# Reading each bucket back in two halves, spread over six groups of a chunk

**Trace summary.** How to read it: one execution, slowest core, us unless ns; L and a number is a source line. 1 busy time by engine, 2 the same in 40 slices (tenths; PEclk the granted TensorE clock), 3 DMA queues, 4 the chain that set the end, 5 groups by cost and what they waited for, 6 DMA issues and landing times. The chain is left out here.

```text
span 7257.2 us, 153131 instructions
## 1 busy us (share of the span) xinstructions
PE 6525.6 (90%) x40083; PEld 4773.2 (66%) x40083; DVE 5007.4 (69%) x19601; ACT 2430.7 (33%) x4587; POOL 4860.6 (67%) x4852
## 2 busy tenths in 40 slices
PE   3999999999998998889999999999999899998765
PEld 2666666666665666667777777777777777777633
DVE  8677777777776666666667676666666667666687
ACT  3565556656563222221112112111121111110154
POOL 3777777777775666667777777777777777773000
PEclk5999999999997666677889898988898889989877
DMA  5444444444443333334445444544544454545511
GB/s 174 140 131 126 136 122 136 122 136 129 128 136 113 103 103 99 102 97 135 142 140 145 129 144 144 147 140 130 143 144 141 120 152 144 148 140 189 163 57 38
DMA packets 557550, 944.47 MB, mean 130 GB/s; under 512 B 152813, under 2 KB 351722, under 8 KB 556938
## 3 DMA queue, kind: packets, MB, share of 16 engines
q1 hardware_dynamic: 378154, 574.21, 27.6%
q0 software_dynamic: 179296, 369.11, 16.1%
HBM read 576.33 MB, written 359.99 MB: 129 GB/s over the span
## 5 line engine op out<-in xcount | busy, mean ns | idle before, releaser
L1832 POOL DMA_INDIRECT sorted_rows<-p_out,p_sidx x3128 | 3186.4, 1019 | 1139.4 <-issue 917.1
L1210 POOL DMA_INDIRECT wgot<-y_parts,widx x1650 | 1594.2, 966 | 563.0 <-issue 502.9
L1292 PE MATMUL wdense_ps<-yb,wcounts 128*128 128x384 bf16 x8036 | 1652.8, 326 | 0.9 <-issue 0.9
L1440 ACT CAST wcounts<-wcounts_ps 128x686 bf16<-128x686 f32 x1476 | 1246.6, 845 | 870.3 <-PE wcounts_ps L1246 849.5
L1884 PE MATMUL p_back_ps<-p_back_hot,p_back 128*128 128x128 f32 x8000 | 1117.3, 299 | 37.6 <-DVE p_back_hot L2115 36.4
L1884 PEld LDWEIGHTS p_back_ps<-p_back_hot,p_back 128*128 128x128 f32 x8000 | 1027.5, 208 | 101.6 <-DVE p_back_hot L2115 46.2
L1292 PEld LDWEIGHTS wdense_ps<-yb,wcounts 128*128 128x128 bf16 x8036 | 786.5, 98 | 458.8 <-issue 2.4
L1868 PE MATMUL p_filt_ps<-p_wg,p_attr 64*128 64x128 f32 x6256 | 1066.8, 319 | 0.1
L1877 PE MATMUL p_values_ps<-p_window,p_hot 128*128 128x128 f32 x6256 | 1024.3, 316 | 9.8 <-ACT p_values L2265 7.8
L2080 DVE TENSOR_SCALAR p_hot<-p_ends_ps,p_wbase 128x512 f32<-128x512 f32 x782 | 585.3, 748 | 647.5 <-PE p_ends_ps L1860 622.5
L1868 PEld LDWEIGHTS p_filt_ps<-p_wg,p_attr 64*128 64x128 f32 x6256 | 896.4, 218 | 198.0 <-issue 196.2
(11 more groups left out here) (248 smaller groups left out, 6006.5 us busy)
## 6 DMA issues: line engine op xcount, KB each, us to landing
p_back<-sorted_rows SPq DMA_DIRECT2D x500, 516.0 KB
p_attr<-in_attr_t SPq DMA_DIRECT2D x782, 128.0 KB
sorted_rows<-zeros SPq DMA_DIRECT2D x39, 2515.5 KB
sorted_rows<-p_out,p_sidx POOLq DMA_INDIRECT x3128
wgot<-y_parts,widx POOLq DMA_INDIRECT x1650
p_rows<-rows_tab SPq DMA_DIRECT2D x782, 2.0 KB
y_parts<-yb SPq DMA_DIRECT2D x7, 1344.0 KB, 5.7
p_window_in<-v_tab SPq DMA_DIRECT2D x131, 64.0 KB
```

The source lines that it names most:

```text
L1210: pool.indirect_dma_start(out=got[:, par, t, :], out_offset=None, in_=y_parts, in_offset=bass.IndirectOffsetOnAxis(ap=idx[:, par, t:t + 1] ...
L1292: m = pe.matmul(sums_ps[:, par, 0:3 * P], counts[:, at, :], yb[:, at, :, :].rearrange("p n f -> p (n f)"), start=at == 0, stop=at == 2 * Y ...
L1440: act.copy(counts[:, half * YH:(half + 1) * YH, 2 * j * SPAN:(2 * j + 2) * SPAN].rearrange("p b (t d) -> p t b d", d=SPAN), counts_ps[:, b ...
L1832: pool.indirect_dma_start(out=sorted_rows, out_offset=bass.IndirectOffsetOnAxis(ap=sidx[:, g, k:k + 1], axis=0), in_=rows[:, g, k, :], in_ ...
```

**Starting point.**

- median of 3 runs: 7249.31 us (7243.51 to 7265.85)
- the profiled execution: 7259.29 us, span 7257.2 us
- TensorE (PE) busy: 6525.6 us, 90%
- VectorE (DVE) busy: 5007.4 us, 69%
- GpSimd (POOL) busy: 4860.6 us, 67%
- ScalarE (ACT) busy: 2430.7 us, 33%
- the scatters of this stage on GpSimd: 3128, busy 3186.4 us, 1019 ns each; idle before them 1139.4 us, of which 917.1 us "issue"
- loads of buckets: 500, 516.0 KB each
- mean TensorE clock: 0.874 of full speed

**Task.**

```python
x = _layernorm(x + _L0_gnn_ref(x, edge_index, edge_weight))
...
g = f_ij @ Wg.T                                  # per edge, 64 -> 128
msg = sp(x[idx_j] @ Wj.T + bj) * g               # idx_j = dst
u = u + jax.ops.segment_sum(msg, idx_i, num_segments=x.shape[0])   # idx_i = src, in random order
```

**Change tried.** Each `load_back` becomes two transfers, of rows 0 to 3 and rows 4 to 7 of each partition's eight. The first still waits for the slot; VectorE waits for both. The eight halves of a chunk go behind groups 2 (one), 3 (two), 4 (one) and 5 (two), and the last two, those of slot 3, behind groups 0 and 1 of the sync queue's next chunk. The order in which the engines use the slots is the same. The tail issues both halves of a bucket one after the other.

```diff
-                    def load_back(n, slot):
-
-                        sp.wait_ge(back_summed, n + 1)
-                        sp.sem_inc(sync_passed, 1)
-                        sp.dma_start(back[:, slot, :, :].rearrange("p j w -> p (j w)"),
-                                     sorted_rows[bass.ds(n * ROW_CAP, ROW_CAP), :].rearrange("(p j) w -> p (j w)", j=K)
+                    def load_back(n, slot, half):
+
+                        if half == 0:
+                            sp.wait_ge(back_summed, n + 1)
+                            sp.sem_inc(sync_passed, 1)
+                        part = slice(half * (K // 2), (half + 1) * (K // 2))
+                        sp.dma_start(back[:, slot, part, :],
+                                     sorted_rows[bass.ds(n * ROW_CAP, ROW_CAP), :].rearrange("(p j) w -> p j w", j=K
+                                                                                             )[:, part, :]
                                      ).then_inc(back_in[slot], 16)
...
-                    def chunk(c, region, first_back, groups, after):
+                    halves = [(slot, half) for slot in range(BACK) for half in range(2)]
+                    here = {2: halves[0:1], 3: halves[1:3], 4: halves[3:4], 5: halves[4:6]}
+                    behind = {0: halves[6:7], 1: halves[7:8]}
+
+                    def chunk(c, first_back, groups, rest=None):
+
                         load_window(c)
                         for g in range(groups):
                             load_group(c, g)
-                            if first_back is not None and g >= CG - BACK:
-                                load_back(first_back + (g - (CG - BACK)), g - (CG - BACK))
+                            if rest is not None:
+                                for slot, half in behind.get(g, ()):
+                                    load_back(rest + slot, slot, half)
+                            if first_back is not None:
+                                for slot, half in here.get(g, ()):
+                                    load_back(first_back + slot, slot, half)
...
-                        chunk(lo, r, None, CG, r)
+                        chunk(lo, None, CG, rest)
                         landed(r)
-                        with sp.Fori(lo + 1, hi - 1) as c:
-                            chunk(c, r, first_back(c), CG, r)
+                        chunk(lo + 1, first_back(lo + 1), CG)
+                        with sp.Fori(lo + 2, hi - 1) as c:
+                            chunk(c, first_back(c), CG, first_back(c) - BACK)
                         if r < REGIONS - 1:
-                            chunk(hi - 1, r, first_back(hi - 1), CG, r + 1)
+                            chunk(hi - 1, first_back(hi - 1), CG, first_back(hi - 2))
+                            rest = first_back(hi - 1)
                         else:
-                            chunk(hi - 1, r, None, LAST_GROUPS, None)
+                            chunk(hi - 1, None, LAST_GROUPS, first_back(hi - 2))
                     for k in range(BACK):
-                        load_back(TAIL + k, k)
+                        load_back(TAIL + k, k, 0)
+                        load_back(TAIL + k, k, 1)
...
-                        dve.wait_ge(back_in[k], loads * 16)
+                        dve.wait_ge(back_in[k], loads * 32)
```

More of the change, by code:

```diff
@@ L1793, in _ @@
                             for c in range(BLOCKS + 1, hi):
-                                chunk(c, r, None, CG, r if c < hi - 1 else r + 1)
+                                chunk(c, None, CG)
                             for name in ("x1_out", "xT_out", "u_out", "v_out"):
                                 sp.wait_ge(nd[name], BLOCKS * 16)
+                            rest = None
                             continue
-                        chunk(lo, r, None, CG, r)
+                        chunk(lo, None, CG, rest)
                         landed(r)
-                        with sp.Fori(lo + 1, hi - 1) as c:
-                            chunk(c, r, first_back(c), CG, r)
+                        chunk(lo + 1, first_back(lo + 1), CG)
+                        with sp.Fori(lo + 2, hi - 1) as c:
+                            chunk(c, first_back(c), CG, first_back(c) - BACK)
                         if r < REGIONS - 1:
-                            chunk(hi - 1, r, first_back(hi - 1), CG, r + 1)
+                            chunk(hi - 1, first_back(hi - 1), CG, first_back(hi - 2))
+                            rest = first_back(hi - 1)
                         else:
-                            chunk(hi - 1, r, None, LAST_GROUPS, None)
+                            chunk(hi - 1, None, LAST_GROUPS, first_back(hi - 2))
                     for k in range(BACK):
-                        load_back(TAIL + k, k)
+                        load_back(TAIL + k, k, 0)
+                        load_back(TAIL + k, k, 1)
                     landed(REGIONS)
@@ L1810, in _ @@
                         for k in range(BACK):
-                            load_back(i * BACK + (TAIL + BACK + k), k)
+                            load_back(i * BACK + (TAIL + BACK + k), k, 0)
+                            load_back(i * BACK + (TAIL + BACK + k), k, 1)
                 @block.gpsimd
```

**Outcome.** Run time stayed within half a per cent, down by 0.30%.

The changed kernel takes 7222.62 us (median of 6 runs, 7210.20 to 7232.37) against 7244.97 us for the kernel before (median of 6, 7240.28 to 7265.85): ratio 0.9970, 95% interval 0.9958 to 0.9981, or 22 us less.

A forecast was written before the change was run, and what follows sets the result against it. GpSimd's issue of scatters was taken to bound most of the edge stage. From 7249 us, 28 us less for smaller stalls, 0 and 2 us more gave 7223 us, range 7180 to 7268 us.

The forecast's parts named there:

- faster: Outcome for the whole kernel: it gets faster by the change, given a chance of 0.50.
- the cause behind the forecast gain: Edge stage: read-back loads of 516 KB lengthen scatters by about 70 us; smaller bursts take some 40% of that away.
- within 0.3%: Outcome for the whole kernel: its time stays within 0.3%, given a chance of 0.38.
- GpSimd sets the pace: Most of the edge stage: GpSimd always has scatters to issue, 1.332 us each, 1.27 us if undisturbed.
- The excess above it: Scatters of the edge stage: 0.06 us each on average, about 140 us, all that smoother traffic can win.
- TensorE and VectorE have slack: Edge stage: both engines have slack below GpSimd's pace; no size given.
- Half of the excess comes from the read-back loads: Edge stage: reads cost about 0.03 us per scatter, about 70 us, judged by a 1.30 us mean with almost no reading.
- The two long scatters that it pointed to: Edge stage: scatters of 1.97 and 1.64 us in groups that also read back a bucket of 516 KB.
- Smaller bursts shrink stalls by 40%, 28 us: Edge stage: if a stall grows faster than the burst, some 40% of 70 us goes, about 28 us.
- One more issue per bucket and shorter lead times cost nothing: Sync queue: about 0.4 us more per bucket on a mostly waiting queue; last half issued over 10 us before use.
- The strongest way named to a slower kernel: Halves move less well, stalls in all six groups: 0.015 us more per scatter, tail 15 us more, 7300 us; slower 0.12.

**Why the prediction came out right, and which step of it was wrong.**

The time came as forecast: 7223 us predicted, 7222.62 measured, and faster was the likeliest outcome named. The mechanism did not. That the two times agree so closely is luck twice over: the cause behind the forecast gain was the wrong one, and the forecast set out from 7249 us, the median of three runs, where six gave 7244.97, so 26 us were forecast and 22 measured. A gain of 0.31%, with 0.19 to 0.42% as its interval, also lies at the edge of the outcome "within 0.3%", and hardly tells the two apart.

The main cause: a scatter that starts on GpSimd while VectorE builds the one-hot matrices of the read-back (`p_back_hot`, a tensor_tensor with both inputs in SBUF, 1.23 us) is held until the build ends, and ends 0.85 us behind it. The hold comes from the build's second SBUF input. This cost 124.4 us of the 138.0 us by which the scatters of regions 1 to 4 exceeded 0.97 us each; in the changed kernel it costs 108.2 of 116.1 us, because its builds begin less often late in a scatter's cycle (69 of 399 instead of 93 begin 0.6 to 1.1 us behind a scatter's start, where they cost about 41 us instead of 63). That is 16 of the 22 us gained; 1 more is in collisions with a second, shorter instruction of VectorE, and some 4 us in plain scatters listed with 0.96 instead of 0.97 us, for which no cause was found. With the build's ramp (the numbers 0 to 127 that it compares with) in PSUM, so that it has one SBUF input, and all transfers as before, the kernel took 7127.76 us; with the change on top 7124.44 us. So without the collisions the change is worth about 3 us, within the spread of the runs.

Point by point:

- GpSimd sets the pace, and its floor is 1.27 us per scatter: right. The excess above it was put at about 140 us; regions 1 to 4 had 138, and with one SBUF input in the build the last scatter started 129 us earlier and the kernel took 127 us less.
- TensorE and VectorE have slack: right for their time. But VectorE's instructions, though off the critical path, were what lengthened those on it.
- Half of the excess comes from the read-back loads, since the mean is 1.30 us in a stretch with almost none: this step failed. The stretch of 30 us with little traffic (70 GB/s) held four of VectorE's builds, so it was no calm reference. Three of its scatters started in one of them and took 1.24, 1.27 and 1.30 us. Besides, 30 us divided by a whole number of scatters gives 1.30 us for 23 and 1.25 for 24, and 1.25 is below the floor. The busy time in the same row was the finer measure: 23.29 us for 23 scatters are 0.043 us over 0.97 each, against 0.057 in the whole stage, so that even by the prediction's own argument a quarter of the excess was left for the loads, not half. The two long scatters that it pointed to (1.97 and 1.64 us) stood in groups with a bucket's load because such groups also have a build: the load and the build of a bucket come in the same rhythm. With only an eighth of each bucket loaded, 102.0 of 138.0 us of excess stayed. One of the three scatters of the stretch and its build, from the timeline of before:

```profile
4926.08 1.23 DVE L2115 TENSOR_TENSOR p_back_hot<-iota_w,p_back 128x1024 f32<-128x1024 f32 x1
4926.88 1.27 POOL L1832 DMA_INDIRECT sorted_rows<-p_out,p_sidx  x1 [0.31 <-issue]
```

- Smaller bursts shrink stalls by 40%, 28 us: the mechanism isn't there; nothing in the trace gave the 40% either. The excess fell by 22 us, mainly because builds fell elsewhere in the scatters' cycle. That the size fits is chance: it was worked out from a cause that another kernel, with the ramp in PSUM, shows to be absent.
- One more issue per bucket and shorter lead times cost nothing: right. VectorE's waits for buckets in the tail went from 40.2 to 38.6 us, and none of note arose ahead of it.
- The strongest way named to a slower kernel, 7300 us by loads that move less well and stalls in all six groups, did not come.

What stays open is why just this change puts the builds in cheaper places. Splitting the loads without moving them gave 7237.39 us against 7254.87 beside it, moving whole buckets 7243.63, and both showed the excess of the full change (117.8 and 116.2 us). Landing times of the scatters, which VectorE awaits before it builds, are not the whole answer: in the changed kernel VectorE could go on 1.4 to 1.9 us behind the end of a group's last scatter (medians of the six groups) instead of 1.4 to 2.4 before, but where the loads were only split it was 1.5 to 2.5. Each excess is also that of one execution, and with whole buckets moved it was one of the two fastest of ten. It may be that the kernel before merely had a costly phase, and that many a small disturbance would have helped; a reduction of 0.69 us ahead of every build made it worse (excess 149.4 us, 7288.23 us, most of that from added work in the tail).

**What to carry to other kernels.**

When an engine that sets the pace has instructions of uneven length, lay the rows of every other engine beside the long ones before blaming the traffic: sort them by what was running when they started. Two causes that come in the same rhythm (here the load of a bucket and its build) can't be told apart by correlation; take one away. And a gain of 0.3% out of a changed phase may go again with the next edit, where the collision behind it was worth 1.8%: moving one input of VectorE's instruction to PSUM took 127 us, nearly six times the studied change.

**What the runs showed of the hardware.**

An indirect scatter of GpSimd that starts inside a tensor_tensor of VectorE with both inputs in SBUF ends 0.84 to 0.85 us behind that instruction's end, however much of it was left (it takes 1.97 us at 0.11 us in, 1.64 us at 0.44, 1.43 us at 0.63). One that starts first isn't held (0.96 us), and neither is one that starts in the first 0.04 us: those up to 43 ns in took 0.96 to 0.98 us, and it was the build that took 1.26 to 1.30 us instead of 1.23, while those from 44 or 45 ns on took up to 2.03 us. So a few nanoseconds between the two starts decide over 1 us of GpSimd's time, and over less than 0.08 us of VectorE's. With one of VectorE's inputs in PSUM it isn't held at all (0.97 us at 0.50 us in), and VectorE's instruction takes 1.23 us as before.

The Trainium skill, page "SBUF — State Buffer", section "Who interferes with whom", says that a VectorE instruction with two SBUF inputs contends with a GpSimd instruction that reads SBUF, and that who blocks is decided by the order of issue. These traces agree: scatters behind the first 0.04 us of a build wait for its end, and earlier ones lengthen the build. The same section reports a probe in which tensor_tensor did not stall DMA, and infers as the reason that making descriptors needs the write interface; for indirect scatters, whose row numbers lie in SBUF, the measured 1.97 us against 0.97 decides otherwise.

VectorE's 16-bit compare `p_bucket_hot` (0.36 us, also two SBUF inputs) adds little: 141 scatters of before start in it, and their excess is 14.5 us, 0.10 us each.
